# First expert layer: gathering rows by an inverse permutation in place of scattering them

### What is the reference?

```python
x = x + 0.5 * ffn(norm(x), ...)
x = x + attn(norm(x), ...)
x = x + 0.5 * ffn(norm(x), ...)

# ffn: one of 8 experts per token, chosen by the floor of a dot product
keys = einsum('btd,d->bt', x, wr) + br
expert_idx = mod(floor(keys).astype(int32), 8)
h = relu(x @ W1[e] + b1[e])          # 128 -> 512
y = h @ W2[e] + b2[e]                # 512 -> 128, kept where expert_idx == e

# attn: linear attention, 16 heads of 8
q, k = elu(x @ Wq + bq) + 1, elu(x @ Wk + bk) + 1
v = x @ Wv + bv
attn = q @ (k^T v)                   # per head
out = sigmoid(x @ Wg + bg) * attn @ Wo + bo
```

### What was edited?

The first layer no longer scatters its rows. The normalised rows go to HBM in token order (into `y_d`). From the slots, VectorE makes one-hot rows, and TensorE multiplies them into the token number of each slot (`find_sources`). GpSimd gathers each tile's 128 rows by these numbers (`gather_rows`). Outputs are stored in slot order, and after the last tile sixteen gathers with addition bring them to `x` (`add_y`). The output bias of attention is added on GpSimd (`add_bias`) and no longer by matmuls. The groups of the norm ahead of attention are smaller, the attention weights are loaded and prepared later, and the fill for the second layer's buffer starts when the third group has arrived.

```diff
-        NORM1 = [(0, 2), (2, 2), (4, 4), (8, 4), (12, 4)]
+        NORM1 = [(0, 2), (2, 2), (4, 2), (6, 2), (8, 4), (12, 4)]
...
+            for g in range(GROUPS):
+                sp.wait_ge(row_ready, (g + 1) * GT // PER_BATCH)
+                sp.dma_start(y_d.rearrange("(t p) d -> p t d", p=P)[:, group(g), :], rows[:, group(g), 0:D]).then_inc(rows_out, 16)
             for e in range(E):
                 sp.dma_start(w2[:, e, :].rearrange("p (c d) -> p c d", c=FC),
...
+            for x in range(EARLY):
+                weights(0, x)
+            attention_loads()
+            late = iter(range(EARLY, NX))
+            for t in range(NT):
+                sp.wait_ge(L[0]["y_evac"], t + 1)
+                sp.dma_start(sorted_d[0][t * P:(t + 1) * P, :], ybuf[:, t % YB, :]).then_inc(stored[0][t % YB], 16)
+                for x in islice(late, 0 if t % 3 == 2 else 1):
+                    weights(0, x)
+            sp.wait_ge(x1_in[2], 16 * NORM1[2][1])
+            sp.dma_start(sorted_d[1].rearrange("(p k) w -> p k w", p=P),
+                         empty_row[:].rearrange("p (a w) -> p a w", a=1).to_broadcast([P, NT, WIDE])).then_inc(filled, 16)
...
+            def gather_rows(t):
+                if t >= XIN:
+                    pool.wait_ge(L[0]["xt_done"], t - XIN + 1)
+                G.indirect_dma_start(
+                    xin[:, t % XIN, 0:D], None, y_d,
+                    bass.IndirectOffsetOnAxis(ap=source[:, t:t + 1].bitcast(U32), axis=0)).then_inc(xin_ready[0][t % XIN], 16)
+            def add_y(j):
+                G.indirect_dma_start(
+                    xres[:, j, :], None, sorted_d[0],
+                    bass.IndirectOffsetOnAxis(ap=pos[:, j:j + 1].bitcast(U32), axis=0),
+                    compute_op=ALU.add).then_inc(x1_in[norm1_of(j)], 16)
+            def add_bias(g):
+                t, m = NORM1[g]
+                pool.wait_ge(x1_in[g], 16 * m)
+                G.tensor_tensor(x1bo[:, t:t + m, :], xres[:, t:t + m, :],
+                                bias_rows[:, 3:4, :].to_broadcast([P, m, D]), ALU.add).then_inc(x1bo_ready, 1)
...
             root(0)
-            dispatch(0)
+            pool.wait_ge(source_ready, 1)
+            pool.wait_ge(rows_out, 16 * GROUPS)
             for t in range(NT):
-                collect(0, t)
-            for g in range(2, len(NORM1)):
-                root(FIRST1 + g - 2)
-                add_y(g)
+                gather_rows(t)
+            for t in range(NT - YB, NT):
+                pool.wait_ge(stored[0][t % YB], moved(t, YB))
+            pool.wait_ge(wa_ready, 1)
+            for j in range(5):
+                add_y(j)
+            root(FIRST1)
+            add_y(5)
+            root(FIRST1 + 1)
+            add_y(6)
+            add_y(7)
+            root(FIRST1 + 2)
+            add_y(8)
+            add_bias(0)
+            add_y(9)
             root(FIRST1 + 3)
+            add_y(10)
+            add_y(11)
+            add_bias(1)
+            add_y(12)
             root(FIRST1 + 4)
+            add_y(13)
+            add_y(14)
+            add_bias(2)
+            add_y(15)
+            add_bias(3)
+            root(FIRST1 + 5)
+            add_bias(4)
+            add_bias(5)
...
+            def find_sources():
+                for j in range(TT):
+                    pe.wait_ge(row_hot_ready, j + 1)
+                    ins = MM(source_ps, row_hot[:, j, :], tile_hot[:, j, :], start=(j == 0), stop=(j == TT - 1))
+                ins.then_inc(source_done, 1)
...
                 for j in range(PER_BATCH):
-                    MM(o_ps[:, j, :], ones16[:, 0:P], bias_parts[:, 3, :], start=True, stop=False)
-                    ins = MM(o_ps[:, j, :], gat[:, k, j * P:(j + 1) * P], wo[:], start=False, stop=True)
+                    ins = MM(o_ps[:, j, :], gat[:, k, j * P:(j + 1) * P], wo[:], start=True, stop=True)
...
+            def slot_sources():
+                dve.wait_ge(routed, 1)
+                step(V.tensor_scalar(tile_of[:], pos[:], 7, None, ALU.logical_shift_right))
+                V.scalar_tensor_tensor(row_of[:], tile_of[:], -float(P), posf[:], ALU.mult, ALU.add)
+                step(V.tensor_tensor(tile_hot[:], tile_of[:].rearrange("p (t o) -> p t o", o=1).to_broadcast([P, TT, NT]),
+                                     tile_no[:], ALU.is_equal))
+                for j in range(TT):
+                    V.tensor_scalar(row_hot[:, j, :], row_no[:], row_of[:, j:j + 1], token_no[:, j:j + 1],
+                                    ALU.is_equal, ALU.mult).then_inc(row_hot_ready, 1)
+                dve.wait_ge(source_done, 1)
+                V.tensor_scalar(source[:], source_ps, -1.0, 0.0, ALU.add, ALU.max).then_inc(source_ready, 1)
...
             run(input_levels(0))
+            inverse_root(FIRST1)
             run(input_levels(1))
-            inverse_root(FIRST1)
-            run(input_levels(2))
             inverse_root(FIRST1 + 1)
-            run(input_levels(3))
-            SIDE = {0: inverse_root_levels(FIRST1 + 2), 1: chain(inverse_root_levels(FIRST1 + 3), input_levels(4)),
-                    3: inverse_root_levels(FIRST1 + 4)}
+            norm1 = lambda g: chain(input_levels(g), inverse_root_levels(FIRST1 + g))
+            SIDE = {0: norm1(2), 1: norm1(3), 2: norm1(4), 4: norm1(5)}
...
-                    V.tensor_tensor(xres[:, v, :], o_ps, xres[:, v, :], ALU.add).then_inc(x2_ready, 1)
+                    dve.wait_ge(x1bo_ready, norm1_of(PER_BATCH * c) + 1)
+                    V.tensor_tensor(xres[:, v, :], o_ps, x1bo[:, v, :], ALU.add).then_inc(x2_ready, 1)
```

More of the change, by code:

```diff
@@ L49 @@
 ID, ROW, WIDE = D, D + 4, D + 4 + D
-WIDTH = (ROW, WIDE)
+WIDTH = (D, WIDE)
 W1, W2, B1, B2, BLOCK = 0, F, 2 * F, 2 * F + FC, 2 * F + FC + D
@@ L58 @@
 AHEAD = 2
+EARLY = 4
 def build(nc, x_d, wq_d, bq_d, wk_d, bk_d, wv_d, bv_d, wg_d, bg_d, wo_d, bo_d,
@@ L121, in build @@
         end0, added_end, adj21, adj20, adj2a, adj2 = (sb(n, [P, E]) for n in ("end0", "added_end", "adj21", "adj20", "adj2a", "adj2"))
-        posf, pos = sb("posf", [P, TT]), sb("pos", [P, TT], I32)
+        posf, pos, pos1 = sb("posf", [P, TT]), sb("pos", [P, TT], I32), sb("pos1", [P, TT], I32)
+        tile_of, row_of = sb("tile_of", [P, TT], I32), sb("row_of", [P, TT])
+        row_no, tile_no, token_no = sb("row_no", [P, P], FP16), sb("tile_no", [P, TT, NT]), sb("token_no", [P, TT])
+        row_hot, tile_hot = sb("row_hot", [P, TT, P], FP16), sb("tile_hot", [P, TT, NT], FP16)
+        source = sb("source", [P, NT], I32)
         past, tef, te0, tef2 = sb("past", [P, NX, E]), sb("tef", [P, NX]), sb("te0", [P, NX]), sb("tef2", [P, NX])
@@ L143, in build @@
         b1_ps = bank[7][:, 0:E * FC]
+        source_ps = bank[6][:, 2 * E * TT:2 * E * TT + NT]
         nt_ps = bank[0][:, 0:S]
@@ L166, in build @@
         x_in = [sem(f"x_in{i}") for i in range(GROUPS)]
-        y_in = [sem(f"y_in{i}") for i in range(len(NORM1))]
+        x1_in = [sem(f"x1_in{i}") for i in range(len(NORM1))]
         route_in, b1_in, b2_in, w_in, wa_in = sem("route_in"), sem("b1_in"), sem("b2_in"), [[sem(f"w{i}_in{k}") for k in range(n)] for i, n in ((1, E // 2), (2, E))], sem("wa_in")
-        empty_set, filled = sem("empty_set"), [sem(f"filled{f}") for f in range(2)]
+        empty_set, filled = sem("empty_set"), sem("filled")
+        rows_out, row_hot_ready, source_done, source_ready = sem("rows_out"), sem("row_hot_ready"), sem("source_done"), sem("source_ready")
         consts_done, dve_step, pool_step = sem("consts_done"), sem("dve_step"), sem("pool_step")
@@ L177, in build @@
              for f in range(2)]
-        xin_ready = [sem(f"xin_ready{u}") for u in range(XIN)]
+        xin_ready = [[sem(f"xin{f}_ready{u}") for u in range(XIN)] for f in range(2)]
         block_ready = [sem(f"block_ready{u}") for u in range(RING)]
-        stored = [sem(f"stored{u}") for u in range(YB)]
-        x1_ready = [sem(f"x1_ready{i}") for i in range(len(NORM1))]
+        stored = [[sem(f"f{f}_stored{u}") for u in range(YB)] for f in range(2)]
+        x1bo_ready = sem("x1bo_ready")
         n2_ready, nt_done, nt_copied = sem("n2_ready"), sem("nt_done"), sem("nt_copied")
@@ L198, in build, with moved @@
         on_act = lambda t: t % 2 == 0
-        def moved(f, k, total, places):
-            return 16 * (f * len(range(k % places, total, places)) + k // places + 1)
+        def moved(k, places):
+            return 16 * (k // places + 1)
         @block.sync
@@ L212, in _, with attention_loads, weights, rows_in @@
                     sp.dma_start(brb[:], br_d.to_broadcast([P, 1])).then_inc(route_in, 16)
[L214 to L217, removed]
+            def attention_loads():
+                for i, w in enumerate((wq_d, wg_d, wk_d, wv_d)):
+                    sp.dma_start(wa[:, i, :], w).then_inc(wa_in, 16)
+                sp.dma_start(wo[:], wo_d).then_inc(wa_in, 16)
+                sp.dma_start(bgh[:], bg_d.rearrange("(n a) -> n a", a=1)).then_inc(wa_in, 16)
```

(90 more changed lines are left out.)

40 lines of the change are left out of this document (15 added, 25 removed).

### What does the profiler show before the change?

One profiled execution on the slowest core, in us unless ns is written; L12 is line 12 of the kernel. 1 busy time (PEld: TensorE's weight loads), 2 busy tenths in 40 slices (PEclk: granted clock), 3 DMA queues, 4 the chain that ended last, 5 costly groups with the idle time before them and its releaser, 6 DMA issues.

```text
span 231.9 us, 3539 instructions
## 1 busy us (share of the span) xinstructions
PE 133.0 (57%) x995; PEld 120.7 (52%) x995; DVE 106.0 (46%) x519; ACT 73.5 (32%) x231; POOL 95.8 (41%) x112
## 2 busy tenths in 40 slices
PE   0010000029999999908899997200008999999910
PEld 0000000019999999803667775100007999999910
DVE  1887014301444343409767587985000555555520
ACT  2046000003443435201776667050003434353400
POOL 6230677500455555537510020387730054555560
PEclk9999999999999999976999999855555999999985
DMA  5999988966881820019920000023728989885000
GB/s 135 296 299 186 301 212 284 405 219 191 303 298 38 278 72 24 23 47 312 284 70 0 1 1 3 0 83 141 280 80 268 318 306 295 277 311 225 17 23 0
DMA packets 31107, 40.03 MB, mean 173 GB/s; under 512 B 3512, under 2 KB 24800, under 8 KB 31088
## 3 DMA queue, kind: packets, MB, share of 16 engines
q1 hardware_dynamic: 28336, 34.48, 48.8%
q0 software_dynamic: 2752, 5.32, 6.8%
HBM read 12.10 MB, written 10.84 MB: 99 GB/s over the span
## 4 chain that ended last, share of the span: by engine, by line
PE 50%; DMA 14%; POOL 13%; DVE 6%; issue 6%; ACT 4%; SPq 3%; POOLq 1%; ACTq 0%
PE bank L519 20%; PE bank L530 17%; POOL sorted L338 11%; DMA sorted<-empty_row 7%; DMA sorted<-rows,pos 3%; PE bank L575 3%; PE bank L501 3%; PE bank L566 2%; DMA xin<-sorted 2%; PE bank L610 1%; ACT rows L385 1%; PE bank L592 1%; ACT nt_sb L438 1%; PE bank L583 1%; POOL out L347 1%
## 5 line engine op out<-in xcount | busy, mean ns | idle before, releaser
L501 PE MATMUL bank<-ident,xin 128*128 128x128 f32 x46 | 14.0, 304 | 53.8 <-DMA xin<-sorted 53.7
L338 POOL DMA_INDIRECT sorted<-rows,pos x32 | 31.7, 991 | 20.1 <-DMA sorted<-empty_row 10.4
L400 ACT ACTIVATE xt<-bank 128x128 f32<-128x128 f32 x46 | 13.2, 286 | 80.1 <-PE bank L501 80.1
L347 POOL DMA_INDIRECT y<-ybuf,xin x23 | 22.6, 983 | 33.8 <-DVE ybuf L924 31.0
L347 POOL DMA_INDIRECT out<-ybuf,xin x23 | 22.6, 984 | 31.6 <-DVE ybuf L930 28.0
L501 PEld LDWEIGHTS bank<-ident,xin 128*128 128x128 f32 x46 | 7.1, 154 | 54.8 <-DMA xin<-sorted 54.7
L328 POOL TENSOR_TENSOR rs<-var,minus_half 128x2 f32<-128x2 f32 (+4 forms) x9 | 11.3, 1254 | 43.1 <-DVE var L675 42.9
L914 DVE TENSOR_SCALAR hid<-bank,blocks 128x128 f32<-128x128 f32 x32 | 9.0, 343 | 37.2 <-PE bank L519 37.2
L519 PE MATMUL bank<-xt,blocks 128*128 128x128 f32 x128 | 21.7, 325 | 0.0
L519 PEld LDWEIGHTS bank<-xt,blocks 128*128 128x128 f32 x128 | 20.2, 240 | 0.1
L385 ACT ACTIVATE rows<-rows,shift,rstd 128x128 f32<-128x128 f32 x32 | 12.6, 480 | 20.6 <-DVE shift L698 20.6
(11 more groups left out here) (157 smaller groups left out, 273.4 us busy)
## 6 DMA issues: line engine op xcount, KB each, us to landing
stage<-blocks SPq DMA_DIRECT2D x18, 578.0 KB, 4.5
spare<-blocks SPq DMA_DIRECT2D x12, 578.0 KB, 3.6
sorted<-empty_row SPq DMA_DIRECT2D x1, 2990.0 KB, 13.9
xin<-sorted SPq DMA_DIRECT2D x23, 130.0 KB, 3.4
blocks<-in_L_ffn_W SPq DMA_DIRECT2D x4, 512.0 KB, 7.8
blocks<-in_L_ffn_W SPq DMA_DIRECT2D x8, 256.0 KB, 5.6
sorted<-empty_row SPq DMA_DIRECT2D x1, 1518.0 KB, 16.3
xin<-sorted SPq DMA_DIRECT2D x23, 66.0 KB, 2.9
```

The source lines that it names most:

```text
L338: G.indirect_dma_start(sorted_d[f], bass.IndirectOffsetOnAxis(ap=pos[:, j:j + 1].bitcast(U32), axis=0), rows[:, j, 0:WIDTH[f]], None).then ...
L347: G.indirect_dma_start((y_d, out_d.rearrange("b s d -> (b s) d"))[f], bass.IndirectOffsetOnAxis(ap=xin[:, t % XIN, ID:ID + 1].bitcast(U32) ...
L400: A.activation(xt[:, t % 3], xt_ps[t % 2], ACT.Copy).then_inc(s["xt_copied"], 1)
L501: T(xt_ps[t % 2], xin[:, t % XIN, 0:D], ident32[:]).then_inc(s["xt_done"], 1)
```

### What were the times without the change?

| | |
|---|---|
| Median of 3 runs | 232.85 us (232.85 to 232.97) |
| Profiled execution, its own time | 233.71 us |
| Its span in the trace | 231.9 us |
| Busy: TensorE | 133.0 us (57%) |
| Busy: VectorE | 106.0 us (46%) |
| Busy: GpSimd | 95.8 us (41%) |
| Busy: ScalarE | 73.5 us (32%) |
| Share of the chain: TensorE, DMA, GpSimd | 50%, 14%, 13% |

### Faster or slower?

The kernel now needs 1.4% more time.

The changed kernel takes 236.06 us, median of 5 runs, beside 232.85 us for the kernel before on the same chip: a ratio of 1.0138, 95% interval 1.0094 to 1.0182: a small loss, clear of the noise but under the 2% that count as a change here. Some executions of a kernel are slow ones, and ratios compare the fast ones alone, so that a ratio can differ a little from the quotient of two medians. The profiled execution took 237.44 us, with a span of 235.7 us.

What follows compares the result with a forecast made beforehand. The first expert layer was taken as bound by how rows reach TensorE. From 232.85 us, 20.5 came off for the front, 1.5 was added for the hand-over and 4 for attention: 217.8 us, range 211.5 to 224.5.

Steps and rivals of the forecast that it cites:

- The front: Up to the first transpose: dropping fill, scatters and reload moves the first layer forward by about 20.5 us.
- At the same length: First expert layer: it starts earlier but takes as long as before, gathers at 1.3 us outrunning TensorE's 1.9 us a tile.
- The hand-over: TensorE's last product to first projection: store, two adding gathers and norm take about 14 us against 12.5, so +1.5 us.
- net +4 us: Attention: GpSimd's added work and VectorE's waits, less what fewer bias matmuls give back, cost 4 us more.
- some 31 us: GpSimd in attention: sixteen gathers (about 20 us), roots and bias additions, against 27.8 us between first and last projections.
- this overlap: Attention: VectorE, in program order, waits for groups to land while the second fill runs; no separate size given.
- The bias additions: GpSimd in attention: over twice the old additions' tiles at 1.27 us for four; fewer bias matmuls give back part.
- The strongest way to slower: Attention: adding gathers at twice the plain spacing, landings to match, 20 us more, about 238 us; chance of slower 0.03.

### Why was the prediction wrong?

The forecast was 217.8 us (211.5 to 224.5); the kernel took 236.06 us, 1.4% more than the kernel before. The main cause: the first layer's outputs no longer come back while TensorE works through the layer, but by sixteen adding gathers that GpSimd issues after it, and attention's layer norm waits for them step by step. From the first to the last of attention's eight query projections the changed kernel took 45.5 us in place of 27.8, and these 17.7 us swallowed nearly all of the 18.6 that the front had gained. With the new front kept, seven expert blocks loaded ahead of the layer, and everything behind the layer's first products as it was (outputs scattered during the layer, norm groups, bias matmuls, place of the fill), the kernel took 220.0 us and attention 27.8.

**The front, right.** The forecast took 20.5 us off the time to the first transpose; the trace has 18.6 (50.57 to 31.94 us). The way to the permutation was priced well: the first gather left at 26.74 us, forecast near 26. The first tile took 5.15 us to land, where about 4 had been counted. Gathers 1.25 us apart kept ahead of TensorE's 1.9 us a tile.

**"At the same length", wrong by 2 us.** From its first transpose to its last product the layer took 49.5 us in place of 47.5. Its later expert blocks were issued between output stores, in one order on SyncE. Loading seven in place of four ahead of the tiles, with the fill already moved, ended the layer 2.5 us earlier and took 3.1 us off the kernel.

**The hand-over, small miss.** From the last product to the first projection the forecast had 1.5 us more, for a store, two adding gathers and the norm; measured were 2.65 more. GpSimd's program puts five adding gathers, not two, ahead of the first root (the power -1/2 of the variances, which VectorE needs to go on): the variance was there at 90.3 us and VectorE then waited 3.54 us for that root. No run has the root further ahead, so what this cost is not shown.

**Attention, "net +4 us", the step that failed.** It measured +17.65. The forecast added up GpSimd's work in attention, some 31 us with every indirect DMA at the plain spacing of 1.3 us, and set it against the 27.8 us of the stage, as if only the total mattered. (It also counted bias additions over twice the old additions' tiles; they are 16 tiles, and GpSimd's old additions were 12.) The total alone does not explain it: in the changed kernel's attention GpSimd was busy 26.4 of 45.9 us (counted to the last projection's end), less than forecast, and six of the sixteen gathers had been issued before it; from its first gather to its last addition it was busy 35.6 of 49.4 us. The trace shows a chain of waits instead: VectorE's statistics wait for gathers to land, GpSimd's next root waits for VectorE, and the next gathers stand behind the root. On the chain through these 45.5 us, landing gathers have 37.9%, or 17 us, and their issue 14.0%; the kernel before has matmuls and ScalarE's steps there. The experiments price the parts of it, by ratios to the kernel before, each uncertain by 1 to 2 us:

- The adding form itself. An adding gather occupies GpSimd 1.57 us where a plain one takes 0.95, and lands in 3.2 us at best where a plain one takes 2.5. With plain gathers and the addition left out the changed kernel was 6.8 us faster; with the fill, the blocks and the bias below put right first, still 5.6, of which in the traces 2.5 lie within attention and 3.2 ahead of its first projection. That is no gain to be had for nothing: with the addition made on VectorE only 1.9 us were left, within the noise. The Trainium skill, "DMA: Bandwidth & Descriptors", section "SWDGE vs HWDGE vs iDMA", says that accumulating in a DMA is tied to GpSimd; no run here shows another engine issuing one.
- The fill of the second layer's buffer. At 97.3 us its 3 MB met the gathers, one of which took 10.8 us to land; VectorE stood 5.45 us and TensorE 6.3, and then ran 5.9 us at a granted clock of 0.50. Starting the fill behind the last gather was worth 3.9 us on the kernel, and attention was 5.3 us shorter. The forecast named this overlap and gave it no term of its own. The Trainium skill, "DMA: Bandwidth & Descriptors", section "Queues, rings and completion order", has the DMA engines taking turns between queues packet by packet; the trace agrees that a gather beside the fill is slowed and not shut out: the one issued at 98.50 us landed at 109.27, before the fill itself at 111.6.
- The bias additions. The forecast counted them as GpSimd time and took the dropped matmuls as a gain for TensorE. With the matmuls put back the kernel was 3.5 us faster and attention 4.5 us shorter: the additions held up GpSimd, and with it VectorE, while TensorE, busy 31.7 of 45.9 us, had room for the matmuls.

With the fill, the late blocks and the bias put right, and the addition left out, the kernel took 219.0 us and attention 33.0, 5.1 more than before. That this lies near the forecast's 217.8 and its +4 does not confirm them: the +4 were to hold a fill beside the gathers, the bias additions and the addition itself, and this kernel has none of them. The remaining 5.1 us fall almost whole between the first and the fifth projection, while gathers still come in (20.2 us, before 15.3); which wait makes them up was not separated, and the smaller norm groups and GpSimd's order were not undone alone.

**The strongest way to slower, near the time by luck.** It was put as adding gathers at twice the plain spacing with landings to match, 20 us more in attention, about 238 us, and held for unlikely. The measured spacing was 1.84 to 1.91 us, 1.5 times the plain one, and the adding form was worth 6.8 us at most; the waits, the fill and the bias additions supplied the rest. The forecast gave 0.04 to a kernel that is not faster, and that was too sure: nothing in the trace had a price for an adding gather, and that was a reason for a wide range.

### What carries over to other kernels?

An engine's idle time inside a stage that another engine bounds is where its work is cheapest; before moving work out of such a stage, write down what that engine must deliver in the next one, item by item and in program order, with what each item waits for, and not as a total. Where one in-order engine supplies both data (gathers) and small results (roots), putting either first delays the other: with six gathers moved ahead of a root, and the bias additions behind both, the kernel took 4.2 us more. A change in two halves should be run as halves: the front, with seven blocks loaded early, gave 5.6% by itself, and together with the back it was a loss.

### What did the runs show of the hardware?

- A gather of 128 rows of 512 bytes with addition occupied GpSimd 1.57 us and landed in 3.2 to 3.3 us undisturbed; without addition 0.95 and 2.5 us.
- Beside a fill of 2,990 KB from another queue, a gather of 64 KB took 10.8 us to land with addition and 9.2 without: the longest landings, against medians of 3.3 and 2.5. With the fill started after the gathers the longest were 5.0 and 2.6.
- VectorE operations on four columns with two SBUF inputs took 1.23 and 1.19 us while GpSimd ran two additions of 128x512 (2.48 us), and 0.16 us with these gone. The Trainium skill, "SBUF — State Buffer", section "Who interferes with whom", says that such a VectorE instruction contends with a GpSimd instruction that reads SBUF; the trace agrees.
- After 6.3 us without work TensorE's granted clock stood at 0.50 (1.2 GHz) for 5.9 us in which it was busy, and a pair of matmuls that takes 0.60 to 0.70 us at a granted clock of 1.00 (2.4 GHz) took 1.06.
